# Gated attention with a mixture of experts: the gate weight loaded third and squared ahead of the exponentials, half two's attention behind them

## The chip, the cores and the metric

The kernel runs on one core of one Trainium2 chip. The metric is the device time of one execution in microseconds; the profile's span goes from the first to the last instruction of that execution.

## The reference

The input x has 4 batches of 256 rows with 256 features (1024 rows), the context 4 × 256 rows of 64.

```python
kv = k_v @ W_k.T + b_k
out = einsum('bij,bjd->bid', layernorm(x), kv)
sim = einsum('bid,bjd->bij', out, kv) * 256 ** -0.5
sim = (sim - mean(sim)) * rsqrt(var(sim) + 1e-6) * ln_gamma + ln_beta
x = x + tanh(g_xattn) * softmax(sim)
h = layernorm(x)
top2 of h @ router_w; softmax over the two
combined = sum over the two of score * (silu(h @ w1g[e]) * (h @ w1u[e])) @ w2[e]
shared = (silu(h @ w_gate) * (h @ w_up)) @ w_down
x = x + tanh(g_ffn) * (combined + shared)
```

There are 8 experts of inner width 512, and the shared part has inner width 1024.

## The kernel before

**Tiles.** The 1024 rows are 8 tiles of 128 (`NT`); tiles 0 to 3 are half one, 4 to 7 half two (`HT` = 4), and a half holds two batches. Each engine has its own program and own queue, written out by hand; semaphores tie them together. An instruction that waits holds everything behind it on its engine.

**Attention.** SyncE issues the loads on one queue (lines 313 to 328): context and key weight, then for each half transposed x (`xT_sb`) and x (`x_sb`), then gate weight and up weight of the shared part (`raws`), the first two experts and the down weight. VectorE centres the context (`centre`, line 514). TensorE computes centred values (`values`), keys (`keys`), the context rows (`ctx_rows`: values times x, two batches of a half) and the similarities (`similarity`), each tile in half a bank. ScalarE copies the results out of the banks (`values`, `keys`, `rows_out`, lines 923 to 940). VectorE takes mean and variance of half one's similarities (`sim_stats`), the inverse root by a bit trick and three Newton steps (`rsqrt`, line 451, eleven linked instructions, each of which waits for the one before), scales them by gamma and takes the row's extreme with beta (`scored`, `largest` in `softmax_in`). ScalarE takes the exponentials with their sums (`exponentials`, line 952), VectorE weighs them and adds x (`weights`, `attended`). For half two the variance comes from squares that ScalarE sums (`ssim`, line 963).

**The shared part's weights** are split in two f16 parts. ScalarE squares each whole weight with a sum (`shared_square`), TensorE adds the sums over the partitions (`norm_shared`), VectorE makes a power of two of it (`shared_exponent`, `shared_scale`), ScalarE writes the high part by halves (`shared_high`) and VectorE the low part by quarters (`shared_low`). h is split in the same way: TensorE transposes it (`trans_h`, banks 5 and 4), ScalarE writes the high part (`hT_high`) and an f32 copy for the router (`hT_copy`), VectorE the low part (`hT_low`).

**The shared part** is a list of slots: for each half eight up chunks (`("up", hf, c)`) and four down tiles. An up chunk is twelve matmuls of 128x512, six into a gate bank and six into an up bank; three bank pairs (`G_BANK`, `U_BANK`, `turn`) take turns, and for half one only two of them from the fourth chunk on. ScalarE takes silu (line 1025), VectorE the product (`shared_product`, line 651) and, for down tiles, the sum into x (line 833). Other work hangs on slots by number: `steps_before` and `steps_after` on VectorE (lines 784 to 810) and ScalarE (line 999), and the router, the second transposes, prefix and table on TensorE. Half two's second chunk waits for the fourth sum of half one:

```python
if hf and c in (1, 2):
    pe.wait_ge(sum_ready, HT)
```

**Warm-up matmuls** (`warm_up(n, bank)`, line 1066) work on zeros and their results are not used: 13 at the start, 10 behind the gate weight's norm, 12 behind half one's exponentials, 8 behind half one's transposes.

**Experts.** Behind the slots come 23 blocks of 128 gathered rows with one expert each: GpSimd gathers, SyncE transposes by DMA, TensorE multiplies (lines 1180, 1188, 1198, 1201), GpSimd adds the rows into the output. Nothing in this part is changed.

## Time and profile before

| what | us |
|---|---|
| median of 3 runs | 223.77 |
| lowest and highest | 222.91, 226.28 |
| the profiled execution's own time | 222.81 |
| its span | 221.0 |
| TensorE busy | 204.7 |
| VectorE busy | 158.1 |
| ScalarE busy | 129.7 |
| mean granted TensorE clock | 0.987 |

The busy times are of the span. A granted clock of 1.00 is 2.4 GHz, 0.50 is 1.2 GHz. Matmuls overlap, so the start of the next one, not the listed length, gives the rate. Where a row has a bracket, it says how long the engine was idle before that instruction and what ended the idle time.

### The profile page before, as it was taken

The numbers are of one execution on the slowest core, as the hardware profiler recorded it, in microseconds if no ns is written. First come the engines' busy times: TensorE is split into PE (matmuls) and PEld (weight loads), VectorE is DVE, ScalarE is ACT, GpSimd is POOL, SyncE is SP. The second block draws the span as 40 slices with busy tenths as digits, with TensorE's granted clock in tenths as the row PEclk, the third lists the DMA queues.
The fourth block names the chain that finished last, engine by engine and source line by source line (L and its number), as shares of the span: only waits on it lengthen the run. The fifth ranks groups of instructions, "written<-read, shape, count | busy, mean of one in ns | idle before, by whom it ended". The sixth has DMA issues, their size and how long they took to land.

```text
span 221.0 us, 4145 instructions
## 1 busy us (share of the span) xinstructions
PE 204.7 (93%) x1156; PEld 127.4 (58%) x1156; DVE 158.1 (72%) x471; ACT 129.7 (59%) x216; POOL 66.6 (30%) x69
## 2 busy tenths in 40 slices
PE   7998579999999989999999999999999999999960
PEld 2564233364798634557776676556656766665640
DVE  2679899997589899699338778878786764444440
ACT  2237929637896084629197888788875344344420
POOL 6000000000000000056102366737086858535432
PEclk9999699999999999999999999999999999999998
DMA  6999900000221620249825888979748586554233
GB/s 175 309 429 423 373 7 0 0 1 3 95 96 28 259 95 0 46 191 217 264 93 154 262 164 247 183 156 266 100 80 119 92 129 89 90 98 49 24 33 43
DMA packets 21896, 30.32 MB, mean 137 GB/s; under 512 B 13778, under 2 KB 17234, under 8 KB 20466
## 3 DMA queue, kind: packets, MB, share of 16 engines
q1 hardware_dynamic: 17312, 23.75, 34.3%
q0 software_dynamic: 4416, 6.03, 19.6%
q10 hardware_dynamic: 146, 0.27, 0.5%
q8 instruction: 11, 0.18, 0.3%
q14 instruction: 11, 0.09, 0.2%
HBM read 21.39 MB, written 5.64 MB: 122 GB/s over the span
## 4 chain that ended last, share of the span: by engine, by line
PE 69%; DVE 23%; ACT 2%; issue 2%; POOLq 1%; DVEq 0%
PE bank L1180 26%; PE bank L1198 8%; PE bank L1251 7%; PE bank L1201 4%; PE bank L1188 4%; PE bank L1235 4%; PE bank L1237 4%; PE bank L1236 4%; PE bank L1069 3%; DVE wsl L591 2%; DVE w1l L492 2%; DVE early L651 2%; PE bank L1138 2%; DVE mid L548 1%; DVE w2l L497 1%
## 5 line engine op out<-in xcount | busy, mean ns | idle before, releaser
L401 POOL DMA_INDIRECT mid<-h_rows,rows x23 | 25.7, 1116 | 111.1 <-DVE rows L766 91.2
L1180 PE MATMUL bank<-w1h,mid 128*128 x184 | 59.0, 379 | 0.0
L426 POOL DMA_INDIRECT out_rows<-early,rows x23 | 37.2, 1617 | 38.4 <-DMA out_rows<-early,rows 29.4
L1180 PE MATMUL bank<-w1l,mid 128*128 x92 | 34.9, 379 | 0.0
L815 DVE SCALAR_TENSOR_TENSOR xT_sb<-bank,act_e,sg 128x512 f32<-128x512 f32 x23 | 17.3, 750 | 20.7 <-PE bank L1180 20.7
L1251 PE MATMUL bank<-wd_sb,early 128*128 128x256 f32 x128 | 29.0, 382 | 0.4 <-DVE early L651 0.4
L1180 PEld LDWEIGHTS bank<-w1h,mid 128*128 128x128 f16 x184 | 18.4, 100 | 18.5
L1251 PEld LDWEIGHTS bank<-wd_sb,early 128*128 128x128 f32 x128 | 24.0, 190 | 4.6 <-DVE early L651 1.3
L997 ACT ACTIVATE sg<-bank,silu_e 128x512 f32<-128x512 f32 x23 | 15.8, 687 | 18.0 <-PE bank L1180 18.0
L1235 PE MATMUL bank<-hTh,wsh 128*128 128x512 f16 x64 | 24.3, 379 | 1.9 <-DVE x_sb L833 0.8
L1237 PE MATMUL bank<-hTh,wsl 128*128 128x512 f16 x64 | 24.2, 379 | 0.0
L1236 PE MATMUL bank<-hTl,wsh 128*128 128x512 f16 x64 | 24.2, 379 | 0.0
L1040 ACT ACTIVATE early<-bank,y_f 128x256 f32<-128x256 f32 x23 | 10.8, 468 | 20.4 <-PE bank L1201 19.2
L1198 PE MATMUL bank<-w2h,early 128*128 x88 | 20.5, 273 | 0.2 <-DVE early L845 0.2
L1198 PE MATMUL bank<-w2l,early 128*128 x88 | 20.5, 273 | 0.0
L492 DVE SCALAR_TENSOR_TENSOR w1l<-stage,wscale,w1h 128x1024 f16<-128x1024 f32 x16 | 20.3, 1276 | 0.0
L901 ACT ACTIVATE w1h<-stage,wscale 128x1024 f16<-128x1024 f32 x16 | 17.4, 1138 | 2.1 <-DVE wscale L472 2.1
L845 DVE SCALAR_TENSOR_TENSOR early<-early,bank 128x512 f16<-128x512 f16 x22 | 15.1, 685 | 3.7 <-ACT early L1032 3.4
L891 ACT ACTIVATE w1h<-stage 128x1024 f16<-128x1024 f32 x16 | 16.7, 1045 | 0.0
L855 DVE SCALAR_TENSOR_TENSOR early<-bank,y_f,early 128x256 f32<-128x256 f32 x23 | 11.0, 479 | 7.1 <-ACT early L1040 7.1
L1069 PE MATMUL bank<-warm 128*128 128x512 bf16 x43 | 14.0, 492 | 1.3 <-DVE warm L512 1.3
L1032 ACT ACTIVATE early<-bank 128x512 f16<-128x512 f32 x22 | 13.1, 597 | 3.0 <-issue 2.0
(212 smaller groups left out, 323.3 us busy)
## 6 DMA issues: line engine op xcount, KB each, us to landing
stage<-in_w SPq DMA_DIRECT2D x8, 1024.0 KB, 5.2
stage<-in_w SPq DMA_DIRECT2D x8, 512.0 KB, 5.6
xT_sb<-in_xT SPq DMA_DIRECT2D x2, 512.0 KB, 6.9
x_sb<-in_x SPq DMA_DIRECT2D x2, 512.0 KB, 8.2
w1l<-in_wg SPq DMA_DIRECT2D x1, 1024.0 KB, 10.8
w1l<-in_wu SPq DMA_DIRECT2D x1, 1024.0 KB, 12.6
wd_sb<-in_wd SPq DMA_DIRECT2D x1, 1024.0 KB, 19.4
h_rows<-w2l SPq DMA_DIRECT2D x2, 512.0 KB, 2.6
```

Of the source, the lines that this page charges most:

```text
L401: pool.indirect_dma_start(out=xg[b % NX], out_offset=None, in_=h_dram, in_offset=bass.IndirectOffsetOnAxis(ap=rows[:, b:b + 1], axis=0)).t ...
L426: pool.indirect_dma_start(out=out, out_offset=bass.IndirectOffsetOnAxis(ap=rows[:, b:b + 1], axis=0), in_=ysb[b % 3], in_offset=None, comp ...
L492: dve.scalar_tensor_tensor(w1l[:, e, k, :], stage[:, e % 2, k * F2:(k + 1) * F2], wscale[:, e, 0:1], w1h[:, e, k, :], ALU.mult, ALU.subtra ...
L815: dve.scalar_tensor_tensor(act[:, :], bank[2][:, :], act_e[:, bass.ds(e, 1)], sg, ALU.mult, ALU.mult).then_inc(act_ready, 1)
L901: se.activation(w1h[:, e, k, :], stage[:, e % 2, k * F2:(k + 1) * F2], ACT.Copy, scale=wscale[:, e, 0:1]).then_inc(high1_ready, 1)
L1069: pe.matmul(bank[b][:, :], warm[:, 0:P], warm[:, :], start=True, stop=True)
L1180: last = pe.matmul(bank[(0, 2)[side]][:, :], x_[s][:, k * P:(k + 1) * P], w_[:, bass.ds(e, 1), k, side * F:(side + 1) * F].rearrange("p a ...
L1198: pe.matmul(y[:, 0:D], aTh[:, c * P:(c + 1) * P], w_[:, bass.ds(e, 1), c, :].rearrange("p a d -> p (a d)"), start=(c == 0 and w_ is w2h), ...
L1235: pe.matmul(b[:, :], wh_, hTh[:, k, cols], start=(k == 0), stop=False)
L1236: pe.matmul(b[:, :], wh_, hTl[:, k, cols], start=False, stop=False)
L1237: last = pe.matmul(b[:, :], wl_, hTh[:, k, cols], start=False, stop=(k == KC - 1))
L1251: last = pe.matmul(bank[Y_BANK[n_down % 3]][:, 0:D], saT[:, m, c * P:(c + 1) * P], wd_sb[:, m, :], start=(m == 0), stop=(m == SC - 1))
```

## The change

The loads: the gate weight is issued third of the large ones, ahead of half two's xT and x. ScalarE: the gate weight's square stands ahead of tanh and of half one's exponentials; half two's value and key copies, its context rows' copy and its squares stand behind them. The variance of tiles 0 and 1 now comes from ScalarE's squares, that of tiles 2 and 3 from VectorE's statistics as before. TensorE computes keys ahead of values, half two's context rows and similarities behind the gate weight's norm; 8 warm-ups instead of 13 at the start, and the 12 and the 8 later ones are left out. `rsqrt` has eight linked instructions instead of eleven. Half two's x statistics stand behind half one's softmax. The gate and up scales move into the second root and between the normed tiles. The first up chunk (`first_up`) takes its matmuls in an order in which the high part of h comes first. The first four chunks of half one have a bank pair each. Half two's h is normed by ScalarE (`normed_here`, slot 5) instead of VectorE. `shared_low(3)` comes ahead of the second root, and `slots` behind the fourth sum.

```diff
-    MAGIC = float(0x5F3759DF)
+    MAGIC = float(0x5F1FFFF9)
+    ROOT_A, ROOT_B = 2.38924456, 0.7044272181454303
+    CUBE = 0.375 * ROOT_B
+    CUBE_ROOT = CUBE ** 0.5
...
+G_BANK, U_BANK, Y_BANK = (0, 1, 3, 5), (2, 7, 4, 6), (7, 4, 3)
...
+    return c % 3 if hf else c if c < 4 else (c + 1) % 2
...
+    return sg_first if not hf and c == 2 else sgs[min(turn(hf, c), 2)]
...
-    for hf in range(2):
-        sp.dma_start(xT_sb[:, :, hf * 512:(hf + 1) * 512], xT[hf]).then_inc(xT_in[hf], 16)
-        sp.dma_start(x_sb[:, hf * HT:(hf + 1) * HT, :], x[:, hf * HT:(hf + 1) * HT, :]).then_inc(x_in[hf], 16)
+    sp.dma_start(xT_sb[:, :, 0:512], xT[0]).then_inc(xT_in[0], 16)
+    sp.dma_start(x_sb[:, 0:HT, :], x[:, 0:HT, :]).then_inc(x_in[0], 16)
     sp.dma_start(raws[:, 0:NS].rearrange("p (k f) -> p k f", k=KC), wg).then_inc(wg_in, 16)
+    sp.dma_start(xT_sb[:, :, 512:], xT[1]).then_inc(xT_in[1], 16)
+    sp.dma_start(x_sb[:, HT:, :], x[:, HT:, :]).then_inc(x_in[1], 16)
     sp.dma_start(raws[:, NS:].rearrange("p (k f) -> p k f", k=KC), wu).then_inc(wu_in, 16)
...
-        link(dve.tensor_scalar(y.bitcast(i32), v.bitcast(i32), 1, None, ALU.logical_shift_right), between)
-        link(dve.tensor_scalar(y.bitcast(i32), y.bitcast(i32), -1.0, MAGIC, ALU.mult, ALU.add), between)
-        for n in range(3):
...
+        link(dve.tensor_scalar(y.bitcast(i32), v.bitcast(i32), -0.5, MAGIC, ALU.mult, ALU.add), between)
+        link(dve.tensor_tensor(p, y, y, ALU.mult), between)
+        if negative:
+            link(dve.scalar_tensor_tensor(q, p, 1.0, v, ALU.mult, ALU.mult), between)
+            link(dve.scalar_tensor_tensor(y, q, ROOT_A, y, ALU.subtract, ALU.mult), between)
+        else:
+            link(dve.scalar_tensor_tensor(q, p, -1.0, v, ALU.mult, ALU.mult), between)
+            link(dve.scalar_tensor_tensor(y, q, ROOT_A, y, ALU.add, ALU.mult), between)
+        link(dve.tensor_tensor(p, y, y, ALU.mult), between)
+        link(dve.scalar_tensor_tensor(q, p, CUBE_ROOT * ROOT_B ** 2, v, ALU.mult, ALU.mult), between)
+        link(dve.scalar_tensor_tensor(q, q, -10.0 / 3.0 * CUBE_ROOT, q, ALU.add, ALU.mult), between)
+        link(dve.scalar_tensor_tensor(to, q, 5.0 * CUBE, y, ALU.add, ALU.mult), between)
...
+    dve.wait_ge(gate_in, 16)
+    mark(dve.tensor_scalar(bet_sb, bet_sb, -1.0, None, ALU.mult))
...
-    dve.wait_ge(gate_in, 16)
-    link(dve.tensor_scalar(bet_sb, bet_sb, -1.0, None, ALU.mult))
-    for t in range(HT):
+    for t in range(2, HT):
         mark(sim_stats(t))
     settle()
-    for t in range(HT):
+    for t in range(2, HT):
         last = dve.bn_aggr(mvs[:, t, :], stats[:, t, :])
     link(last)
-    link(dve.tensor_tensor(var[:, 0:HT], mvs[:, 0:HT, 1], cvar[:, 0:HT], ALU.add))
+    mark(dve.tensor_tensor(var[:, 2:HT], mvs[:, 2:HT, 1], cvar[:, 2:HT], ALU.add))
+    dve.wait_ge(ssim_ready, 2)
+    link(dve.scalar_tensor_tensor(var[:, 0:2], ssim[:, 0:2], 1.0 / TB, cvar[:, 0:2], ALU.mult, ALU.add))
+    rsqrt(rs[:, 0:HT], var[:, 0:HT], 0, HT, negative=True)
+    softmax_in(0, HT)
     dve.wait_ge(x_in[1], 16)
-    between = [x_stats(t) for t in range(HT, NT)]
-    rsqrt(rs[:, 0:HT], var[:, 0:HT], 0, HT, between, negative=True)
-    assert not between
-    softmax_in(0, HT)
+    for t in range(HT, NT):
+        x_stats(t)()
+    settle()
     x_variance(HT, NT)
-    shared_exponent(0)()
-    settle()
-    shared_scale(0)()
     weights(0, HT)
     for t in range(HT):
         attended(t)()
-    shared_exponent(1)()
     for t in range(HT):
         stats_of(t)
     settle()
-    shared_scale(1)()
-    settle()
     norm_variance(0, HT)
-    dve.wait_ge(ssim_ready, HT)
+    dve.wait_ge(ssim_ready, NT - 2)
     link(dve.scalar_tensor_tensor(var[:, HT:NT], ssim[:, HT:NT], 1.0 / TB, cvar[:, HT:NT], ALU.mult, ALU.add))
-    rsqrt(rh[:, :], var[:, :], 0, NT)
+    def idle():
+        pass
+    rsqrt(rh[:, :], var[:, :], 0, NT, [idle, idle, idle, shared_exponent(0), idle, shared_scale(0)])
     norm_offset(0, HT)
-    link(dve.tensor_scalar(rs[:, HT:NT], rh[:, HT:NT], -1.0, None, ALU.mult))
...
+    def normed(tiles):
+        dve.wait_ge(rh_ready, 1)
+        for t in tiles:
...
-    normed(0)
+    normed(range(0, 2))
+    shared_exponent(1)()
+    mark(dve.tensor_scalar(rs[:, HT:NT], rh[:, HT:NT], -1.0, None, ALU.mult))
+    normed(range(2, 3))
+    settle()
+    shared_scale(1)()
+    normed(range(3, 4))
     shared_low(0)
     hT_low(0)
     shared_low(1)
...
-        11: [starts, slots],
+        11: [starts],
...
-        0: [second_stats],
-        2: [second_factor],
-        3: [lambda: normed(1)],
-        4: [lambda: shared_low(3)],
+        1: [second_stats],
+        2: [lambda: shared_low(3)],
+        4: [second_factor],
...
-        11: [lambda: scale_of(1)],
+        11: [slots, lambda: scale_of(1)],
...
+    def rows_out(b):
+        se.wait_ge(oT_done, b + 1)
+        se.activation(oT_sb[:, b * TB:(b + 1) * TB], bank[3 + b][0:C, 0:TB], ACT.Copy).then_inc(oT_ready, 1)
...
+    def rows_out_last():
+        se.wait_ge(oT_done, 3)
+        se.activation(oT_sb[:, 512:2 * 512], bank[4][0:C, :], ACT.Copy).then_inc(oT_ready, 1)
...
+    def sim_squares(a, b):
+        for t in range(a, b):
+            se.wait_ge(sim_done, t // 2 + 1)
+            se.activation(z_sb[:, t, :], sim_of(t), ACT.Square, accum_out=ssim[:, t:t + 1]).then_inc(ssim_ready, 1)
+    mean_key(0)
     values(0)
     keys(0)
     rows_out(0)
-    values(1)
-    keys(1)
     rows_out(1)
+    sim_squares(0, 2)
+    shared_square(0)
     se.wait_ge(gate_in, 16)
     se.activation(tanhs[:, :], gates, ACT.Tanh).then_inc(tanh_ready, 1)
-    shared_square(0)
...
     exponentials(0, HT)
+    values(1)
+    mean_key(1)
+    keys(1)
+    rows_out_last()
+    sim_squares(HT, NT)
     shared_square(1)
-    for t in range(HT, NT):
-        if t % 2 == 0:
-            se.wait_ge(sim_done, t // 2 + 1)
-        se.activation(z_sb[:, t, :], sim_of(t), ACT.Square, accum_out=ssim[:, t:t + 1]).then_inc(ssim_ready, 1)
     for m in range(2):
         shared_high(m, 0)
...
+    def normed_here():
+        se.wait_ge(x1_ready, NT)
+        se.wait_ge(sact_ready, 3)
+        se.wait_ge(rh_ready, 2)
+        for t in range(HT, NT):
+            se.activation(h_sb[:, t, :], x_sb[:, t, :], ACT.Identity, scale=rh[:, t:t + 1], bias=offh[:, t:t + 1]).then_inc(h_too_ready, 1)
...
     hT_high(0)
-    hT_copy(0)
     for m in range(2):
         shared_high(m, 1)
+    hT_copy(0)
     exponentials(HT, NT)
...
-        5: [lambda: square2(0)],
+        5: [lambda: square2(0), normed_here],
...
+            if not hf and c == 3:
+                se.wait_ge(x1_ready, NT)
...
-    warm_up(13, 7)
+    warm_up(8, 7)
...
+    def mean_key(hf):
+        pe.wait_ge(ctxc_ready, hf + 1)
...
+        if b == 2:
+            pe.wait_ge(oT_ready, 2)
+        o = bank[(3, 4, 4, 4)[b]][0:C, b // 3 * TB:(b // 3 + 1) * TB]
...
-        if b % 2:
+        if b != 2:
             last.then_inc(oT_done, 1)
...
-        pe.wait_ge(oT_ready, t // HT + 1)
+        pe.wait_ge(oT_ready, min(t // 2, 2) + 1)
...
     pe.wait_ge(ctx_in, 16)
-    values(0)
     pe.wait_ge(bk_in, 16)
     pe.wait_ge(ones_row, 1)
     keys(0)
+    mean_key(0)
+    values(0)
     for b in range(2):
         ctx_rows(b)
-    values(1)
     for t in range(HT):
         similarity(t)
+    values(1)
     keys(1)
-    for b in range(2, 4):
-        ctx_rows(b)
-    for t in range(HT, NT):
-        similarity(t)
+    mean_key(1)
...
-                pe.wait_ge(sact_ready, 3)
-            pe.wait_ge(h_ready, hf * HT + t + 1)
+                pe.wait_ge(sact_ready, 4)
+            pe.wait_ge(h_too_ready if hf else h_ready, t + 1)
...
     norm_shared(0)
+    for b in range(2, 4):
+        ctx_rows(b)
+    for t in range(HT, NT):
+        similarity(t)
     warm_up(10, 7)
     pe.wait_ge(scales_ready, 1)
     norm_shared(1)
-    pe.wait_ge(exp_ready, HT)
-    warm_up(12, 7)
     trans_h(0)
-    warm_up(8, 7)
+    def first_up():
+        gate, up = bank[G_BANK[0]][:, :], bank[U_BANK[0]][:, :]
+        for m, b in ((0, gate), (1, up)):
+            for k in range(KC):
+                pe.wait_ge(hTh_ready, k + 1)
+                pe.wait_ge(highs_ready, m + 1)
+                pe.matmul(b, wsh[:, m, k, 0:P], hTh[:, k, 0:512], start=(k == 0), stop=False)
+            pe.wait_ge(lows_ready, m + 1)
+            for k in range(KC):
+                pe.matmul(b, wsl[:, m, k, 0:P], hTh[:, k, 0:512], start=False, stop=False)
+        for k in range(KC):
+            pe.wait_ge(hTl_ready, k + 1)
+            for m, b in ((0, gate), (1, up)):
+                last = pe.matmul(b, wsh[:, m, k, 0:P], hTl[:, k, 0:512], start=False, stop=(k == KC - 1))
+        last.then_inc(sup_done, 1)
...
-            if hf == 0 and c % 2 == 0:
+            if hf == 0 and c == 3:
+                pe.wait_ge(z_ready, NT)
+            if hf == 0 and c in (2, 4, 6):
...
-            if n_up in (0, SC):
+            if n_up == SC:
                 pe.wait_ge(hTl_ready, KC * (hf + 1))
...
-            for m, b in ((0, bank[G_BANK[turn(hf, c)]]), (1, bank[U_BANK[turn(hf, c)]])):
+            if n_up == 0:
+                first_up()
+            for m, b in () if n_up == 0 else ((0, bank[G_BANK[turn(hf, c)]]), (1, bank[U_BANK[turn(hf, c)]])):
```

## Rows read from the trace of the kernel before

**Rows 1.** The chain of waits in the page, share of the span by engine:

```profile
PE 69%; DVE 23%; ACT 2%; issue 2%; POOLq 1%; DVEq 0%
```

**Rows 2.** Order of time on TensorE: start us, us, instruction, in brackets idle before:

```profile
34.21 0.38 PE L1235 MATMUL bank<-hTh,wsh 128*128 128x512 f16 x1 [0.45 <-DVE hTl L631]
...
36.79 0.38 PE L1235 MATMUL bank<-hTh,wsh 128*128 128x512 f16 x1
...
42.43 0.39 PE L1235 MATMUL bank<-hTh,wsh 128*128 128x512 f16 x1 [0.29 <-DVE early L651]
...
52.46 0.38 PE L1235 MATMUL bank<-hTh,wsh 128*128 128x512 f16 x1 [0.39 <-DVE wsl L591]
...
78.32 0.39 PE L1235 MATMUL bank<-hTh,wsh 128*128 128x512 f16 x1 [0.77 <-DVE x_sb L833]
```

**Rows 3.** Order of time on SyncE's queue, and the page's DMA issues:

```profile
4.01 0.60 SPq L317 DMA_DIRECT2D w1l<-in_wg  x1
...
4.65 0.65 SPq L318 DMA_DIRECT2D w1l<-in_wu  x1
...
w1l<-in_wg SPq DMA_DIRECT2D x1, 1024.0 KB, 10.8
...
w1l<-in_wu SPq DMA_DIRECT2D x1, 1024.0 KB, 12.6
```

**Rows 4.** Order of time on TensorE, first 14 us:

```profile
6.93 1.24 PE L1078 MATMUL bank<-early 64*128 64x64 f32 x8
...
9.09 1.92 PE L1093 MATMUL bank<-xT_sb,kvc_sb 128*64 128x256 f32 x8
...
11.89 1.94 PE L1101 MATMUL bank<-early 64*128 64x256 f32 x8
```

**Rows 5.** Order of time on VectorE:

```profile
5.54 0.61 DVE L519 TENSOR_SCALAR early<-early,cmean 64x256 f32<-64x256 f32 x2
...
13.07 1.56 DVE L545 BATCH_NORM_STATS2 stats<-bank 128x6 f32<-128x256 f32 x4 [1.12 <-PE bank L1101]
...
15.27 0.17 DVE L454 TENSOR_SCALAR r_y<-var 128x4 int32<-128x4 int32 x1
...
18.78 0.88 DVE L548 SCALAR_TENSOR_TENSOR mid<-bank,rs,params 128x256 f32<-128x256 f32 x2
...
25.30 1.40 DVE L574 BATCH_NORM_STATS2 stats<-x_sb 128x6 f32<-128x256 f32 x4
...
30.16 1.38 DVE L637 TENSOR_SCALAR xT_sb<-x_sb,rh,offh 128x256 f32<-128x256 f32 x4
...
32.78 1.28 DVE L631 SCALAR_TENSOR_TENSOR hTl<-bank,hTh 128x512 f16<-128x512 f32 x2
```

**Rows 6.** Order of time on ScalarE:

```profile
8.21 0.38 ACT L935 ACTIVATE kvc_sb<-bank 128x256 f32<-128x256 f32 x1 [5.16 <-PE bank L1078]
...
16.71 0.59 ACT L940 ACTIVATE early<-bank 64x512 f32<-64x512 f32 x1 [0.75 <-PE bank L1093]
...
17.30 1.90 ACT L911 ACTIVATE wsh<-w1l 128x2048 f16<-128x2048 f32 x1
...
22.41 0.19 ACT L955 ACTIVATION_READ_ACCUMULATOR mid<-mid,nmax 128x1 f32 x1
...
25.82 2.25 ACT L918 ACTIVATE wsh<-w1l,wscale_s 128x1024 f16<-128x1024 f32 x2
```

**Rows 7.** TensorE's stop, and stretches with each engine's busy time (x count), PEclk, DMA:

```profile
24.63 0.56 PE L1123 MATMUL bank<-sumsq_s,ones 128*128 128x1 f32 x2 [2.67 <-ACT wsh L911]
...
24.50:27.50 3.00, 2.87 (x8) 1.31 (x9) 2.47 (x14) 3.00 (x10) 0.00 (x0) 0.50 0.88 336
...
29.10:30.60 1.50, 0.01 (x1) 0.00 (x0) 1.33 (x8) 0.00 (x0) 0.00 (x0) 1.00 0.00 0
```

**Rows 8.** Order of time on VectorE ahead of the fourth sum:

```profile
76.36 0.36 DVE L721 TENSOR_TENSOR mid<-hot_e,pre 128x64 f32<-128x64 f32 x2
...
77.78 0.48 DVE L833 SCALAR_TENSOR_TENSOR x_sb<-bank,tanhs,x_sb 128x256 f32<-128x256 f32 x1
```

More of the change, by code:

```diff
@@ L251, in gated_attention_moe @@
         SIM_BANK = (0, 1, 3, 6)
[L252 removed]
+        G_BANK, U_BANK, Y_BANK = (0, 1, 3, 5), (2, 7, 4, 6), (7, 4, 3)
         def turn(hf, c):
[L256 removed]
+            return c % 3 if hf else c if c < 4 else (c + 1) % 2
         def gate_out(hf, c):
[L259 removed]
+            return sg_first if not hf and c == 2 else sgs[min(turn(hf, c), 2)]
         def used(hf, c):
[L263 to L265 removed]
+            taken = [n for n in range(c) if turn(hf, n) == turn(hf, c)]
+            return max(taken) + hf * SC + 1 if taken else None
         def sim_of(t):
@@ L926, in keys @@
                 se.activation(kmean[:, b:b + 2], bank[6][0:C, b:b + 2], ACT.Copy).then_inc(kmean_ready, 1)
+            def keys(hf):
+                b = hf * 2
                 se.wait_ge(kmean_ready, hf + 1)
```

32 lines of the change are left out of this document (6 added, 26 removed).

## The prediction

> **What bounds the kernel now.** I read the chain of waits first: TensorE has 69% of it and VectorE 23% [rows 1]. In the order of time it changes hands. Up to 34.21 us it runs through VectorE and ScalarE; from then on TensorE works nearly without a break. So the order of time on TensorE came next [rows 2]. An up chunk is twelve matmuls, 36.79 − 34.21 = 2.58 us. The first chunk starts when the last low part of h is written. Later TensorE stops three times: ahead of the fourth chunk (42.43, where 36.79 + 2 × 2.58 = 41.95 was possible: 0.48), ahead of the seventh (52.46: bracket 0.39, about 0.5 with the modelled end of the matmul before it) and ahead of half two's second chunk (78.32: bracket 0.77, in the same way 0.9). Behind that it follows its own queue. The time is therefore "when does the first up chunk end", plus these stops. An earlier end there moves everything behind it, since every later transfer waits for the kernel's own results.
>
> **The transfers.** The gate weight is issued at 4.01 and lands 10.8 us later, at 14.8; the up weight, issued at 4.65, lands 12.6 later, at 17.25 [rows 3]. That is 2.4 us for 1 MB, in the order of issue. Put third, the gate weight overtakes two halves (xT and x) of 1 MB together, and lands at 14.8 − 2.4 = 12.4; the second x half lands in its place at 14.8. Upper bound: as long under way as now, from the issue place at about 2.8 on, 13.6.
>
> **Up to half one's softmax.** The context is centred at 5.54 + 0.61 = 6.15 [rows 5]. With five warm-ups fewer and the keys put ahead, TensorE is free then. From there: values 1.24 (now at 6.93), 7.45; ScalarE's copy 0.38 [rows 6], 7.9; context rows 1.92, 9.8; similarities 1.94, 11.7 [rows 4]. Now they end at 11.89 + 1.94 = 13.83. The copy of the context rows, 0.59 now, is split in two, and only the second batch's lies between the second context rows and its similarities, beside the first batch's. Then VectorE: two statistics instead of four (0.8, half of 1.56), 0.64 for average and variance as now (13.07 + 1.56 to 15.27), and the root. That took 15.27 to 18.78 = 3.51 us with four statistics of 0.35 between, so 0.2 for each of eleven steps [rows 5]. Eight steps are 1.6. Softmax starts at 11.7 + 0.8 + 0.6 + 1.6 = 14.7 instead of 18.78: 4.1 earlier. ScalarE's square of the gate weight, 1.9 and 0.1 for its sum [rows 6], runs from 12.4 to 14.4. The first exponential wants ScalarE at 15.95 (softmax start plus the 1.25 that scaling and maximum take). So the square is hidden, with 1.4 us to spare behind tanh. Now the last exponential's sum ends at 22.60 [rows 6]; with 4.1 less, 18.5.
>
> **The price: half two's attention.** Values, keys, two context rows, their copy, four similarities and four squares of half two now come behind 18.5. The value copy ends at 18.9. Two context rows are 1.92, four similarities 1.94 [rows 4], the copy between them 0.59 [rows 6]. But TensorE has by then stood since about 14.7. Now it stands for 2.67 us up to 24.63, and the granted clock is 0.50 (the 1.2 GHz level) over 24.5 to 27.5, with 2.9 us of work in it [rows 7]. So I let the context rows run at 1.2 GHz, 3.5 us, end 22.4 (at 2.4 GHz: 20.8). Copy to 23.0, similarities at 2.4 GHz again to 24.9 (at 1.2 GHz: 26.6), last two squares to 25.6. VectorE alone would be there sooner: now it is 25.30 + 1.40 − 18.78 = 7.9 us from the start of softmax to the end of the statistics [rows 5]; less 0.8 for a wait and the gate weight's scale that go, plus 1.4 and 0.1 for half two's x statistics that come in, plus 0.6 for the variance, from 14.7 on: 23.9. VectorE gets a new wait of 1.7 for ScalarE's squares; its whole queue stands behind it, and ScalarE's too stands behind the row copy.
>
> **To the end of the first up chunk.** VectorE: 25.6, variance 0.2, eight steps 1.6, offset 0.2: 27.6; four normed tiles 1.38 [rows 5], with the up weight's exponent and scale between them (done at 29.0): 29.3. ScalarE: square of the up weight to 27.6, first high part to 28.7 (two take 2.25 [rows 6]); the second waits for the scale, 29.0 to 30.1; high parts of h to 30.7 and 31.2. TensorE: first matmul at 30.7, seven more from 31.2 to 32.7. VectorE: low part of the up weight to 30.8, of h to 31.4 and 32.05 (two take 1.28 [rows 5]). The last four matmuls end at 33.6; now the chunk ends at 36.79. That is 3.2 earlier.
>
> **The clock there.** The twelve and the eight warm-up matmuls are gone. From the end of the ten (27.0) to 30.7 TensorE has one norm and eight transposes. In the trace an idle 1.5 us (29.1 to 30.6) leaves the clock at 1.00, an idle 2.67 lets it fall [rows 7]. Here no gap is over 1.5, but the sparse stretch is 3.7 long. Bounds: nothing, or 3.1 us at 1.2 GHz, which hold 7 matmuls of 0.43, the other five at 0.215: end 34.95, 1.35 later. I take the middle, 0.7, as neither row is nearer. The Trainium skill, page "TensorE: Matmul & The Clock Gate", section "Part 4: PE-mode transpose", says that transposes do not count as TensorE activity the way matmuls do. By that rule the sum loses the whole 1.35; no row here shows transposes alone. It is part of rival two.
>
> **Behind it.** The fourth bank pair removes the stop of 0.48: the fourth chunk can start at 33.6 + 0.7 + 2 × 2.58 = 39.5, and it waits only for half two's scores, read by about 36. The low part of the last weight quarter moves ahead of the second root: −0.5 for the seventh chunk. The slots moved behind the fourth sum take 77.78 − 76.36 = 1.42 us [rows 8] out of the way of the sum that TensorE waits for: −0.9, all of that stop. The 1.42 then stand before expert 1's scale; bounds nothing or, if all of it came back, +0.5; I take nothing, as TensorE's next products are two chunks away. New on ScalarE: four norms of half two, each like the 0.38 copy, in the row before silu seven; half two's transposes may wait for them 0 to 1.5, by my schedule 0.2. The remaining waits (extra semaphore, sums taken from squares instead of statistics) I take at nothing beyond the steps counted.
>
> **Sum.** −3.2 + 0.7 − 0.48 − 0.5 − 0.9 + 0.2 = −4.2. The profiled execution took 222.81 (span 221.0), so 218.6. The median of the three runs, 223.77, lies 0.96 above it; I put half of that on: 219.1 us.
>
> **Rivals.**
> 1. The clock stays at its upper level. The context rows end 1.6 sooner, then VectorE's own 23.9 and ScalarE's chain leave 1.25 of it, and the first chunk loses nothing (0.7): 219.1 − 1.95 = 217.1. For it speaks that the page gives 0.987 as the mean clock, one fall in 221 us; against it, that TensorE stands 4 us here where 2.67 were enough.
> 2. The clock is low in both places: similarities at 1.2 GHz (+1.7) and the whole 1.35 at the first chunk (+0.65): 219.1 + 2.35 = 221.4. For it: the removed warm-ups, and the transposes. Against it: 3.5 us of work in the context rows come ahead of the similarities, and 3 us were enough for the rise at 27.5 to 28.
> 3. The gain is lost on half two's side: square, four norms and silu seven stand in one row on ScalarE, and the transposes, with the eighth chunk behind them, wait 1.5 instead of 0.2: 220.4. For it: these steps lie between two chunks of 2.58 us. Against it: only VectorE's second root, some 3 us earlier, is their other condition.
> 4. Slower than before: the gate weight blocks ScalarE. Its square stands in the queue ahead of all exponentials. Should the requests be served side by side, each us of landing after 13.9 is one on the path. The 4.7 against the median are eaten from a landing at 18.6 on; a landing at 20 gives 219.1 + 6.1 = 225.2. Against it: the landings above are in order and 2.4 us apart.
>
> **Numbers.** My case 0.45 (own range 218.0 to 220.3), rival one 0.17, two 0.25, three 0.09, four 0.04. Two per cent of the median are 4.5 us, about what a measurement of this kernel can tell from no change. Faster by more is under 219.3: rival one and six tenths of my case, 0.44. Slower by more is over 228.2, half of rival four: 0.02. The range, 216.3 to 222.4, goes from below rival one to above rival two and leaves out the upper end of rival three's and all of rival four's.
>
> **What would show it.** Softmax of half one at 14.7; the gate weight's square over before 15.9; granted clock 0.50 under the context rows at 19 to 22; half two's squares over at 25.6 and VectorE idle about 1.7 ahead of that variance; first up matmul at 30.7, chunk over between 33.6 and 35; no stop ahead of the fourth and seventh chunk and of half two's second. It is wrong where the first chunk ends after 36, or where it ends at 34 and the span doesn't follow.

## The result and the profile after the change

Predicted were 219.1 us (216.3 to 222.4). Measured, over 20 runs each: median 223.5 after the change (219.51 to 227.98), 222.94 before it (222.33 to 226.28). The ratio of the two is 0.9927, interval 0.9900 to 0.9953, within 2% of no change; it is taken without the slow executions, those more than 1.5% above the fastest of their kernel, and 12 of the changed kernel's 20 are such. So the spread is itself the finding: the changed kernel's executions lie over 8 us, and 18 of the kernel before's 20 over 1.5. The median is outside the range, 4.4 us above the forecast.

The profiled execution took 220.82 us (span 219.0), against 222.81 (221.0) before and 218.6 forecast for it. The page's head, its clock row and the shares of its chain of waits, which stand beside [rows 1]:

```profile
span 219.0 us, 4090 instructions
...
PEclk9796799999999999999999999999999999999997
...
PE 79%; DVE 9%; ACT 5%; DMA 2%; issue 1%; POOLq 1%; DVEq 0%
```

VectorE's share of the chain went from 23% to 9%, so what the change does to the order of work, it does. But the clock row has two dips in its first five slices (27 us); before, it had one. In the order of time on TensorE (start us, us, instruction; in brackets idle before it), beside [rows 2, 4, 7]:

```profile
1.28 3.44 PE L1100 MATMUL bank<-warm 128*128 128x512 bf16 x8 [1.28 <-DVE warm L517]
4.89 1.07 PE L1113 MATMUL bank<-early 65*64 65x512 f32 x2 [0.17 <-DMA early<-in_ctx_w]
...
6.65 1.10 PE L1109 MATMUL bank<-early 64*128 64x64 f32 x8
8.22 3.42 PE L1129 MATMUL bank<-xT_sb,kvc_sb 128*64 128x256 f32 x8 [0.47 <-ACT kvc_sb L947]
11.58 1.99 PE L1137 MATMUL bank<-early 64*128 64x256 f32 x8
...
20.74 3.67 PE L1129 MATMUL bank<-xT_sb,kvc_sb 128*64 128x256 f32 x8 [4.78 <-ACT kvc_sb L947]
25.10 1.99 PE L1137 MATMUL bank<-early 64*128 64x256 f32 x8 [0.68 <-ACT early L956]
...
33.13 0.88 PE L1260 MATMUL bank<-hTh,wsh 128*128 128x512 f16 x2 [0.85 <-ACT hTh L999]
...
36.00 0.38 PE L1292 MATMUL bank<-hTh,wsh 128*128 128x512 f16 x1
...
53.24 1.79 PE L1183 MATMUL bank<-ident,xT_sb 128*128 128x128 f32 x8
```

The same eight matmuls of L1129 and L1093 that take 1.92 at 2.4 GHz [rows 4] take 3.42 here, and 3.67 at half two's, behind an idle 4.78. The stretches of those two, and the one from the ten warm-ups to the first up matmul (each engine's busy time with its count, granted clock, DMA share, GB/s):

```profile
8.00:11.00 3.00, 2.78 (x7) 1.61 (x8) 1.97 (x10) 1.26 (x4) 0.00 (x0) 0.50 0.99 403
18.60:24.40 5.80, 3.66 (x8) 1.67 (x8) 5.63 (x23) 2.84 (x10) 0.00 (x0) 0.50 1.02 429
28.00:33.20 5.20, 3.41 (x18) 1.57 (x15) 4.64 (x23) 4.65 (x6) 0.00 (x0) 1.00 0.02 3
```

The second low stretch was forecast, the first wasn't. In the third the clock is full: in this execution the 0.7 us that the sum set aside there was not spent. ScalarE and VectorE, beside [rows 5, 6]; first ScalarE (the gate weight's square, half one's first exponential, half two's four norms), then VectorE (half one's statistics, softmax, half two's variance):

```profile
13.47 1.91 ACT L920 ACTIVATE wsh<-w1l 128x2048 f16<-128x2048 f32 x1
...
17.86 0.51 ACT L976 ACTIVATE mid<-mid,nmax 128x256 f32<-128x256 f32 x1 [2.30 <-DVE nmax L558]
...
52.47 2.06 ACT L994 ACTIVATE xT_sb<-x_sb,offh,rh 128x256 f32<-128x256 f32 x4
```

```profile
13.68 0.76 DVE L551 BATCH_NORM_STATS2 stats<-bank 128x6 f32<-128x256 f32 x2 [3.04 <-PE bank L1137]
...
16.61 0.88 DVE L554 SCALAR_TENSOR_TENSOR mid<-bank,rs,params 128x256 f32<-128x256 f32 x2
...
28.07 0.16 DVE L624 SCALAR_TENSOR_TENSOR var<-ssim,cvar 128x4 f32<-128x4 f32 x1 [2.38 <-ACT mid L961]
```

The square is over 2.5 us ahead of the exponential, which waits for VectorE and not for it. Softmax starts at 16.61: 2.2 earlier than before, where 4.1 were forecast.

The account of the profiled execution, by the start of a chunk, in us earlier than before [rows 2]:

- first up chunk over: 36.79 → 36.00, 0.79 (forecast 2.5, clock charge included)
- fourth chunk: 42.43 → 41.18, 1.25; the stop ahead of it is gone
- seventh: 52.46 → 50.65, 1.81; that stop is gone too
- eighth: 56.06 → 55.01, 1.05; the transposes ahead of it lose 0.76
- half two's second: 78.32 → 76.34, 1.98; its stop is gone, and the span follows: 2.0

So behind the first chunk the sum holds (1.2 more by the end, 1.7 forecast, the difference being the transposes). What is missing lies ahead of it: the chunk was forecast over at 34.3 and is over 1.7 later, since VectorE begins half two's variance at 28.07 and not at 25.6, 2.5 late, less the 0.7 not spent. Another 2.7 lie between this execution and the median.

### The profile page after: what moved, and what is told of

The parts are those of the page before. It is cut to its first block, busy times and chain, and to the rows that moved or that the text cites. A ratio compares the mean times of both kernels' runs of the same rounds, so it can differ in the third digit from the quotient of the medians.

```text
span 219.0 us, 4090 instructions
## 1 busy us (share of the span) xinstructions
PE 200.6 (92%) x1131; PEld 126.0 (58%) x1131; DVE 154.1 (70%) x455; ACT 131.7 (60%) x225; POOL 69.2 (32%) x69
## 4 chain that ended last, share of the span: by engine, by line
PE 79%; DVE 9%; ACT 5%; DMA 2%; issue 1%; POOLq 1%; DVEq 0%
PE bank L1214 27%; PE bank L1309 11%; PE bank L1232 9%; PE bank L1235 4%; PE bank L1222 4%; PE bank L1292 4%; PE bank L1294 4%; PE bank L1293 4%; PE bank L1129 3%; DMA early<-in_ctx_w 2%; PE bank L1137 2%; PE bank L1172 2%; DVE early L661 1%; ACT xT_sb L994 1%; POOLq L57 1%
## 5 line engine op out<-in xcount | busy, mean ns | idle before, releaser
L404 POOL DMA_INDIRECT mid<-h_rows,rows x23 | 27.0, 1173 | 108.7 <-DVE rows L776 89.2
L429 POOL DMA_INDIRECT out_rows<-early,rows x23 | 38.5, 1674 | 35.8 <-DMA out_rows<-early,rows 27.5
L1294 PE MATMUL bank<-hTh,wsl 128*128 128x512 f16 x60 | 22.7, 379 | 0.0
L1293 PE MATMUL bank<-hTl,wsh 128*128 128x512 f16 x60 | 22.7, 379 | 0.0
L1292 PE MATMUL bank<-hTh,wsh 128*128 128x512 f16 x60 | 22.7, 379 | 0.0
L1214 PEld LDWEIGHTS bank<-w1l,mid 128*128 128x128 f16 x92 | 9.0, 98 | 7.9
```

Of the source, the lines that this page charges most:

```text
L404: pool.indirect_dma_start(out=xg[b % NX], out_offset=None, in_=h_dram, in_offset=bass.IndirectOffsetOnAxis(ap=rows[:, b:b + 1], axis=0)).t ...
L429: pool.indirect_dma_start(out=out, out_offset=bass.IndirectOffsetOnAxis(ap=rows[:, b:b + 1], axis=0), in_=ysb[b % 3], in_offset=None, comp ...
L1214: last = pe.matmul(bank[(0, 2)[side]][:, :], x_[s][:, k * P:(k + 1) * P], w_[:, bass.ds(e, 1), k, side * F:(side + 1) * F].rearrange("p a ...
L1292: pe.matmul(b[:, :], wh_, hTh[:, k, cols], start=(k == 0), stop=False)
L1293: pe.matmul(b[:, :], wh_, hTl[:, k, cols], start=False, stop=False)
L1294: last = pe.matmul(b[:, :], wl_, hTh[:, k, cols], start=False, stop=(k == KC - 1))
```

## The experiments

`before` in this section is the kernel before, measured on the same chip beside the variants. The figures are the median, the range in parentheses, then the ratio to `before` with its 95% interval in square brackets, where there is one. Each variant has one traced execution. Four theories stood at first. A: the two idle places in the head (for the context's landing, for the value copy) let the clock fall, and filling them brings it back. The others put the loss to the idle ahead of half two's context rows, to a later step, or to the count of warm-ups at the start.

**Filling the head, or more warm-ups, or the second stop.** e1 and e2, on the changed kernel:

```diff
             keys(0)
+            warm_up(2, 7)
             mean_key(0)
             values(0)
+            warm_up(2, 7)
```
```diff
-            warm_up(8, 7)
+            warm_up(13, 7)
```

> The changed kernel plus two warm-up matmuls in each of TensorE's two short stops of the head (behind the first keys, behind the first values). Theory A (the head lost its time to the clock: five warm-ups fewer and two stops of 0.5 us let it fall at 7.9 us): granted clock 1.00 up to 16 us, the first eight context-row matmuls take 1.9 instead of 3.42 us, softmax of half one starts at about 15.2 instead of 16.61, and the first up chunk ends some 1.4 us earlier, 34.6 instead of 36.0; span about 217.6. Rival B (the order of keys, values and copies is the slow part): softmax start stays at 16.4 to 16.6, span at 219. If the clock's fall comes from TensorE's small matmuls and not from its stops, it falls here too and the span stays at 219.

> The changed kernel with 13 warm-ups at the start, as before, instead of 8. TensorE gets to the keys 2.2 us later (7.0 instead of 4.9). Theory A: the clock stays at 1.00 through the head, context rows take 1.9, and are over at about 11.1, no later than the 11.64 of the changed kernel although they start later; softmax starts at about 16.1; span 218.5. Rival B (order, not clock): everything behind the keys comes up to 1.5 us later, softmax at 18, span 220.5.

e3 fills the 4.8 us ahead of half two's context rows; e4 is e1 and e3 together:

```diff
             norm_shared(0)
+            pe.wait_ge(oT_ready, 2)
+            warm_up(20, 4)
             for b in range(2, 4):
                 ctx_rows(b)
```

> The changed kernel plus 20 warm-up matmuls (4.3 us) in TensorE's stop of 4.8 us ahead of half two's context rows. Theory A (half two's context rows are on the path and slow by the clock): they take 1.9 instead of 3.67 us, VectorE's stop ahead of the second variance shrinks from 2.38 to about 0.7, first up matmul about 1.5 earlier; first chunk ends at 34.5, span 217.5. Rival C (VectorE or ScalarE bounds this stretch anyway): the stop shrinks but the first up matmul moves by less than 0.5.

> Both fillings together. Theory A: the two gains add, since the head moves all that follows it: first chunk ends at 33.0 to 33.3, span about 216.2, ratio to the kernel before 0.978 to 0.982, and the runs lie closer together than those of the changed kernel, which went from 219.5 to 228.0, if that spread comes from where the clock falls. Rival: the spread stays as wide, then it has another cause, and the gain is under 2 us against the changed kernel.

Measured (before: 223.06, 222.08 to 226.79): e1 223.9 (223.4 to 227.36), ratio 1.004 [1.0001, 1.0078]; e2 223.06 (220.49 to 224.93), 0.9945 [0.9902, 0.9989]; e3 222.28 (221.17 to 226.01), 0.993 [0.9893, 0.9968]; e4 223.13 (217.98 to 224.29, four runs). None moves the median by what its theory wanted. The traces say why. e1 (the traced execution is its slowest, 227.36), order of time on TensorE, and below it three stretches of it:

```profile
1.27 3.60 PE L1100 MATMUL bank<-warm 128*128 128x512 bf16 x8 [1.27 <-DVE warm L517]
5.43 1.97 PE L1113 MATMUL bank<-early 65*64 65x512 f32 x2 [0.56 <-DMA early<-in_ctx_w]
...
11.47 3.67 PE L1129 MATMUL bank<-xT_sb,kvc_sb 128*64 128x256 f32 x8
15.07 3.78 PE L1137 MATMUL bank<-early 64*128 64x256 f32 x8
...
26.02 3.67 PE L1129 MATMUL bank<-xT_sb,kvc_sb 128*64 128x256 f32 x8 [3.05 <-ACT kvc_sb L947]
30.38 1.99 PE L1137 MATMUL bank<-early 64*128 64x256 f32 x8 [0.68 <-ACT early L956]
```
```profile
5.40:11.00 5.60, 5.57 (x16) 2.62 (x16) 4.90 (x18) 0.56 (x3) 0.00 (x0) 1.00 1.03 413
11.00:18.00 7.00, 7.00 (x17) 4.02 (x16) 0.00 (x0) 2.28 (x9) 0.00 (x0) 1.00 1.03 424
18.00:26.00 8.00, 4.98 (x16) 3.33 (x15) 6.66 (x30) 4.59 (x14) 0.00 (x0) 1.00 1.02 416
```

Everything up to 29.7 us runs at 1.2 GHz: the keys 1.97 instead of 1.07, the context rows 3.67 instead of 1.92, the similarities 3.78 instead of 1.94. Work issued one piece behind the other from 5.4 to 23.0 didn't lift it, so filled stops don't bring back a level that hasn't been reached, and as the whole cause A falls. What fillings do once the level is there, this run doesn't show; those with thirteen warm-ups do. And the granted-clock column is 1.00 all the while, so in this head only durations tell the level. Read by durations, the warm-ups at the start begin 0.43 us apart, at 1.2 GHz, in every profile of this study; before the change thirteen of them, started at 1.27, fill 5.73 us up to the values at 6.93, and the context rows run at full clock [rows 4]. The prediction took five of them away at no price.

e2, thirteen warm-ups and nothing else, has the head at full clock and loses the time behind it:

```profile
9.16 1.94 PE L1129 MATMUL bank<-xT_sb,kvc_sb 128*64 128x256 f32 x8 [0.47 <-ACT kvc_sb L947]
...
20.20 3.68 PE L1129 MATMUL bank<-xT_sb,kvc_sb 128*64 128x256 f32 x8 [4.59 <-ACT kvc_sb L947]
24.56 3.78 PE L1137 MATMUL bank<-early 64*128 64x256 f32 x8 [0.68 <-ACT early L956]
28.27 4.24 PE L1100 MATMUL bank<-warm 128*128 128x512 bf16 x10
```

Half two's similarities take 3.78 instead of the changed kernel's 1.99 and the ten warm-ups 4.24 instead of 2.33, at a granted clock of 0.50 over 20.0 to 32.0. The first up matmul comes at 34.99, later than the changed kernel's 33.13 although softmax starts 0.5 earlier, at 16.07.

**Is it the count?** Theory D: the clock is low when the kernel starts, and eight warm-ups leave its rise in the head to chance. e5 is the kernel before with nothing changed but its thirteen warm-ups made eight:

> The kernel before with 8 warm-ups at the start instead of 13, nothing else. New theory D: in every profile the warm-ups take 634 ns each at 1.2 GHz, so the head begins at the low level and the level rises only while TensorE works densely; 8 warm-ups (3.4 us) end before that, 13 (5.6 us) mostly don't. Then this kernel, whose values would start at 6.2 instead of 6.93, has runs in which values, keys and context rows go at 1.2 GHz: its runs spread over more than 3 us and its median is no better, 222.5 to 225. Rival E (the number does nothing in the old order, only the new order's stops lower the clock): 0.3 to 0.7 us faster than the kernel before in the median, with the same spread.

Measured 226.79 (224.89 to 231.24), before 222.83: ratio 1.0113 [1.0033, 1.0194], and by the medians 4 us. Its lowest run lies above six of the seven of before. The order of time on TensorE in its slowest execution, 231.24, the only one traced, beside [rows 4]:

```profile
1.27 3.27 PE L1069 MATMUL bank<-warm 128*128 128x512 bf16 x8 [1.27 <-DVE warm L512]
6.65 1.17 PE L1078 MATMUL bank<-early 64*128 64x64 f32 x8 [2.11 <-DVE early L519]
7.76 1.97 PE L1082 MATMUL bank<-early 65*64 65x512 f32 x2
...
9.70 3.65 PE L1093 MATMUL bank<-xT_sb,kvc_sb 128*64 128x256 f32 x8
...
15.04 3.73 PE L1101 MATMUL bank<-early 64*128 64x256 f32 x8
```

D holds for the count: the loss and its spread appear in the kernel before with that one number changed. The way there is not quite the one expected. In this execution the level is reached: the values run in 1.17, as before the change (1.24). Then it is lost: the keys behind them take 1.97, and the granted clock is 0.95 over 5.5 to 7.7 and 0.50 over 7.7 to 20. Ahead of the values TensorE waits 2.11 us for the centred context; thirteen warm-ups last until it is there [rows 4, 5].

**Thirteen warm-ups and fillings together.** e9: thirteen, and e3's twenty fillings. e10: e1's fillings as well. e11: e10 with the gate weight's transfer put back behind xT and x:

```diff
-            sp.dma_start(raws[:, 0:NS].rearrange("p (k f) -> p k f", k=KC), wg).then_inc(wg_in, 16)
             sp.dma_start(xT_sb[:, :, 512:], xT[1]).then_inc(xT_in[1], 16)
             sp.dma_start(x_sb[:, HT:, :], x[:, HT:, :]).then_inc(x_in[1], 16)
+            sp.dma_start(raws[:, 0:NS].rearrange("p (k f) -> p k f", k=KC), wg).then_inc(wg_in, 16)
```

> The changed kernel with 13 warm-ups at the start and 20 in the stop ahead of half two's context rows. Theory D: both places keep the clock; context rows of half one and of half two 1.9 each in the profile, first up chunk ends at 33.5 to 34, median 217.5 to 219, ratio 0.978 to 0.985, most runs within 1.5 us. If only the second place mattered it would be no better than the kernel with that filling alone (median 222.28). Rival E: as the kernel with 13 warm-ups alone, 222 to 223.

> The same with two more warm-ups in each of the two short stops of the head. Theory D: as with 13 and 20, or up to 0.5 us slower where the four fillings are in the way at the low level, and a narrower spread, since the stops of 0.4 and 0.5 us are gone. If the stops let the clock fall, this kernel is the better of the two by its median, by 0.5 us or more.

> All fillings, with the gate weight issued behind half two's xT and x again, as in the kernel before. The gate weight landed at 11.1 in the changed kernel's profile; it would land near 13.5 to 14.8, its square end at 15.5 to 16.8, and the first exponential wants ScalarE at about 15.5 to 16. Theory: 0 to 0.8 us slower than all fillings, since the square moves past the start of the exponentials; rival (the load order does nothing here): the same within 0.3.

Measured: e9 219.95 (218.21 to 220.55), 0.9824 [0.9744, 0.9905]; e10 220.52 (219.25 to 222.18), 0.9857 [0.9771, 0.9943]; e11 222.18 (219.8 to 223.33), 0.9898 [0.9788, 1.0008]. With thirteen warm-ups and the fillings the change is worth 2.9 and 2.3 us by the medians (e9, e10), and their four runs each lie over 2.3 and 2.9. The load order: in e11 the gate weight's square waits for its data and starts at 13.90, yet the first exponential starts at 17.50, in e10 at 17.57. So up to softmax that part of the change is worth nothing that shows. e11's fillings end late, in part because they ran slow (the trace lists 19 of the 20):

```profile
16.85 6.86 PE L1100 MATMUL bank<-warm 128*128 128x512 bf16 x19 [0.24 <-issue]
```

In e10 they begin at 16.04 and take 5.65. The 0.8 between the two starts is the load order after all: the fillings stand behind the gate weight's norm, which waits for its square. Half two's context rows start at 23.64 in e11, 3.3 after the value copy that they need. A fixed count of fillings has a price of its own when it runs slow.

**One part at a time.** e12: thirteen, and twelve fillings instead of twenty. On e12, e13 puts the moved slots back ahead of the fourth sum, e14 gives half two's norms to VectorE (in the place of ScalarE's `normed_here`; the waits for them, not shown, change with it), e15 puts the old root of eleven steps back.

```diff
-                11: [starts],
+                11: [starts, slots],
...
-                11: [slots, lambda: scale_of(1)],
+                11: [lambda: scale_of(1)],
```
```diff
-                4: [second_factor],
+                4: [second_factor, lambda: normed(range(HT, NT))],
...
-                5: [lambda: square2(0), normed_here],
+                5: [lambda: square2(0)],
```

> The changed kernel with 13 warm-ups at the start and 12 (instead of 20) ahead of half two's context rows. In two profiles the 20 ran in part at 1.2 GHz and ended 1 to 3 us after ScalarE's value copy. Theory D: 12 are enough to keep the level and are out of the way even at 1.2 GHz (5.1 us from 16.6 at the latest); median 218.5 to 220, no worse than with 20. Rival F (the stop needs the full filling): the context rows fall to 3.6 us in some runs, median above 220.5.

> Kernel with 13 and 12 warm-ups, and the slots ahead of the fourth sum again as in the kernel before. The step of the prediction that gave 0.9: the stop ahead of half two's second chunk (0.77 by its bracket) comes back, and the time grows by 0.7 to 1.0. Rival: the DVE time moved behind the sum was paid back later, then the time stays within 0.3.

> Kernel with 13 and 12 warm-ups, and half two's h normed by VectorE behind its second root again instead of by ScalarE. ScalarE's four took 2.06 us in the changed kernel, and the transposes, 0.9 us when nothing holds them, took from 53.24 to 55.01. Theory: the eighth chunk starts 0.6 to 0.8 earlier and the kernel is that much faster. Rival: VectorE's product of the sixth chunk comes later by 1.4 and takes it back, within 0.3.

> Kernel with 13 and 12 warm-ups, and the root with its eleven steps instead of eight. Three steps of 0.2 in the head and three ahead of the first chunk's scales: by the prediction's reckoning the first chunk comes 1.0 to 1.2 us later (ScalarE's chain hides a little of the second 0.6), and the time grows as much. Rival G: ScalarE's squares and weight parts set this stretch, VectorE has slack, and the growth is 0.6 (the head's part) or less.

Measured (before 223.56): e12 220.28 (218.02 to 224.35); e13 221.24 (219.25 to 224.81); e14 219.34 (217.67 to 221.08), 0.9778 [0.9713, 0.9844]; e15 224.59 (220.43 to 225.32). Four runs each with spreads of 3 to 6 us don't order parts of 0.9 us; the traces do. In e13 the stop is back, with the releaser that [rows 2] had:

```profile
79.89 0.39 PE L1294 MATMUL bank<-hTh,wsh 128*128 128x512 f16 x1 [0.77 <-DVE x_sb L842]
```

Its start is 1.15 behind the matmul before it, which is 0.93 over the usual 0.22. In e14 the transposes of half two cost less:

```profile
53.14 1.04 PE L1183 MATMUL bank<-ident,xT_sb 128*128 128x128 f32 x8
...
54.16 0.38 PE L1294 MATMUL bank<-hTh,wsh 128*128 128x512 f16 x1
```

From their start to the eighth chunk 1.02, in the changed kernel 55.01 − 53.24 = 1.77: VectorE's norms are 0.75 cheaper there. Half two's second chunk follows as early, at 75.48, so nothing of it is taken back up to there. Behind it this execution is 1.2 us longer than the changed kernel's, 0.48 of it a stop for a transpose by DMA in the experts' part at 157.03, so its span doesn't show the gain. e15's time says nothing of the root: the clock was low in its profiled execution from half two's context rows to the similarities. Twelve fillings at full clock end too early: in e13, e14 and e15 they take 2.75 and leave TensorE idle for 2.17, 2.17 and 2.76, and half two's context rows take 2.37, 3.59 and 2.88, in e13 and e15 with the similarities at 3.78 behind them.

**Fillings released in portions.** What was open: whether the 218 us of e12's two fastest executions can be had each time, and what the root is worth once the clock is steady. e16 has thirteen warm-ups, e1's fillings, e14's norms, and seventeen fillings in five portions, each released by a step of half one's softmax, so that they neither run out early nor stand in the way late:

```diff
             norm_shared(0)
+            pe.wait_ge(oT_ready, 2)
+            warm_up(4, 4)
+            pe.wait_ge(z_ready, 1)
+            warm_up(4, 4)
+            for n, count in ((1, 4), (2, 3), (3, 2)):
+                pe.wait_ge(exp_ready, n)
+                warm_up(count, 4)
             for b in range(2, 4):
                 ctx_rows(b)
```

e17 is e16 with the old root; e18 is e16 with the changed kernel's head (eight, nothing filled there).

> The changed kernel with 13 warm-ups at the start, two in each short stop of the head, 17 in the long stop in five portions, each released by a step of half one's softmax (4, 4, 4, 3, 2), and half two's h normed by VectorE. Theory D: the clock is held in both places whatever the moment of its rise; context rows of both halves 1.9 each; median 217.7 to 219.2, ratio 0.974 to 0.982, spread under 3 us. Rival: the spread of 4 us and more stays, then filling doesn't hold the clock, and the median is above 219.5.

> The same with the root's eleven steps. Prediction's reckoning: +1.0 to +1.2 us. Rival G: +0.6 or less, since ScalarE's chain hides the second root's three steps.

> The kernel with the portions and VectorE's norm, but with the changed kernel's head: 8 warm-ups and unfilled short stops. Theory D: the head is at 1.2 GHz in part or whole in most runs: median 1.5 to 4 us above the kernel with the full filling, spread over 3 us. Rival: within 0.5 us of it, then the long stop alone was the loss.

Measured (before 223.31, 222.43 to 224.98): e16 219.01 (217.74 to 219.57), 0.98 [0.9758, 0.9842]; e17 220.44 (220.03 to 222.0), 0.9879 [0.9819, 0.9939]; e18 221.03 (219.16 to 222.69), 0.9862 [0.9798, 0.9926]. e16's six executions lie within 1.8 us. Its order of time on TensorE:

```profile
1.27 4.35 PE L1100 MATMUL bank<-warm 128*128 128x512 bf16 x13 [1.27 <-DVE warm L517]
5.56 1.07 PE L1113 MATMUL bank<-early 65*64 65x512 f32 x2
...
8.89 1.94 PE L1129 MATMUL bank<-xT_sb,kvc_sb 128*64 128x256 f32 x8
10.76 1.99 PE L1137 MATMUL bank<-early 64*128 64x256 f32 x8
...
17.69 2.12 PE L1100 MATMUL bank<-warm 128*128 128x512 bf16 x9 [0.33 <-ACT mid L976]
19.92 1.94 PE L1129 MATMUL bank<-xT_sb,kvc_sb 128*64 128x256 f32 x8
...
30.58 0.88 PE L1269 MATMUL bank<-hTh,wsh 128*128 128x512 f16 x2 [0.85 <-ACT hTh L999]
...
33.45 0.38 PE L1301 MATMUL bank<-hTh,wsh 128*128 128x512 f16 x1
```

No idle in brackets stands ahead of either group of context rows, both take 1.94, and the first chunk is over at 33.45, although this execution's context landed 0.66 later than the changed kernel's did. That is 3.34 earlier than before [rows 2]. e18 undoes the head alone: keys 1.97, context rows 3.68 at 10.26, softmax at 18.89 instead of 15.79 (in its slowest execution), and the median of four runs 2.0 up, the spread 3.5. e17 undoes the root alone. From the first statistic to softmax, on VectorE, first e16, then e17:

```profile
12.86 0.76 DVE L551 BATCH_NORM_STATS2 stats<-bank 128x6 f32<-128x256 f32 x2 [2.16 <-PE bank L1137]
...
15.79 0.88 DVE L554 SCALAR_TENSOR_TENSOR mid<-bank,rs,params 128x256 f32<-128x256 f32 x2
```
```profile
13.52 0.76 DVE L549 BATCH_NORM_STATS2 stats<-bank 128x6 f32<-128x256 f32 x2 [3.10 <-PE bank L1135]
...
17.05 0.88 DVE L552 SCALAR_TENSOR_TENSOR mid<-bank,rs,params 128x256 f32<-128x256 f32 x2
```

2.93 against 3.53: 0.6 for three steps of 0.2. At the second root TensorE's idle time ahead of the transposes is 0.87 in e17 and 0.27 in e16, another 0.6, so ScalarE's chain hides none of it (rival G). Together 1.2. The medians differ by 1.4, which agrees but proves little, since the clock also differs between the two profiles.

**Three places, over all profiles.** Each profile is one execution, but together they show where the clock is lost. Half one's context rows take 1.92 or 1.94 at full clock:

| warm-ups and stops in the head | profiles | at full clock |
|---|---|---|
| eight | changed kernel, e1, e3, e4, e5, e18 | 0 of 6 |
| thirteen, new order, stops open | e2, e9, e12, e13, e14, e15 | 3 of 6 |
| thirteen, new order, stops filled | e10, e11, e16, e17 | 4 of 4 |
| thirteen, old order | kernel before | 1 of 1 |

Half two's context rows are at full clock in 0 of 3 profiles with nothing ahead of them (changed kernel, e1, e2), in 1 of 4 with twelve fillings, in 5 of 5 with twenty and in 3 of 3 with the portions. The third place is the first up chunk. From its start to the next chunk it is 2.87 or 2.88 in the changed kernel and ten variants, but 4.4 to 4.6 in e3, e10, e17 and e18; of these only e17, with its old root, has an edit in the stretch ahead of it. e10, its first matmuls and two stretches:

```profile
32.27 1.10 PE L1264 MATMUL bank<-hTh,wsh 128*128 128x512 f16 x2 [0.84 <-ACT hTh L999]
```
```profile
28.00:32.20 4.20, 2.48 (x13) 1.10 (x10) 3.83 (x19) 3.65 (x6) 0.00 (x0) 1.00 0.02 4
32.20:34.00 1.80, 1.67 (x4) 0.53 (x5) 1.80 (x4) 1.80 (x4) 0.00 (x0) 0.58 0.00 0
```

All four are among the nine profiles in which half two's context rows ran at full clock; in the six in which they ran slow or partly slow, this chunk was at full clock each time. Why, no run shows.

## Why the prediction was wrong

**The step that failed: "Up to half one's softmax".** It took the context rows at 1.92, full clock, and put the five removed warm-ups and the two stops of the new head (0.48 and 0.47 in the profile) at nothing. The context rows ran at 1.2 GHz, 3.42, and softmax began at 16.61 and not at 14.7. Of these 1.9 us, 1.5 are the clock, 0.24 the context, centred at 6.39 and not at 6.15. The remaining 0.2 are the gap ahead of the context rows and the similarities' start. e5, e18 and e16 show the cause from both sides; that the open stops have a part in it, the table above shows.

**The median.** It sits 2.7 above the profiled execution, and several executions lose up to 7 us more than this one; no case of the prediction had that. Only one execution of the changed kernel is traced, so how the rest comes about is argued from the variants. Each of the three places has a slow case in them: with keys, values and context rows at 1.2 GHz softmax starts at 18.40 (e3), 18.89 (e18) or 21.89 (e1); similarities at 1.2 GHz put 1.8 on top (e2); the first up chunk costs 1.5 to 1.7 more (e10, e18). In the changed kernel, executions with spans of 217.8 to 220.5 have mean granted clocks of 0.969 to 0.978, those of 224.1 to 224.5 have 0.928 to 0.943, the others between read 0.951 to 0.977, and one of 226.2 reads 0.988, so the mean misses part of it, as e1's column does. Thirteen warm-ups alone don't end the spread: e2's ten runs lie over 4.4. With thirteen and with twenty fillings or the portions it is 1.8 to 3.5 (e9, e10, e11, e16, e17; four to six runs each).

**Misread, behind it.** The text counted "one fall in 221 us" from a mean clock of 0.987. The column reads 1.00 at the start too, where the warm-ups run at 1.2 GHz. The duration of one warm-up in the same trace, 0.43 us from start to start, twice that of a later one, would have said so. The Trainium skill, page "TensorE: Matmul & The Clock Gate", section "What's actually happening" of Part 1, says that the default state is throttled and that activity releases it. The trace agrees: warm-ups 0.43 us apart at the start, some 0.22 among the ten at 27.02.

**Rival two: not in this execution, but in others.** "The clock is low in both places" (similarities and first chunk) gave 221.4, nearest to the median of what was priced. In the profiled execution neither holds: the similarities took 1.99, and the first chunk's stretch had a full clock over one norm and eight transposes. But the similarities took 3.78 in e2, e13 and e15, 1.8 more where it priced 1.7, and the first up chunk ran slow in e3, e10, e17 and e18, 1.5 to 1.7 more where it priced 1.35. No profile has both. Against it the prediction held that 3.5 us of work come ahead of the similarities and that 3 were enough for the rise; in e2 3.68 were not. The Trainium skill's rule on transposes (same page as in the prediction, "Part 4: PE-mode transpose") would have the clock low at the first chunk. The changed kernel's trace shows none of it (1.00 over 28.0 to 33.2); four of the fifteen profiles of the new order show such a fall, and in them transposes and stops stand side by side, so that the two can't be told apart.

**What came as reckoned.** Half two's context rows at 1.2 GHz: 3.67 for 3.5. Eight steps of the root in 1.6; the root's value again in e17. The gate weight landed at 11.1, earlier than the 12.4 put down, and its square was hidden; rival four had no ground, and e11 shows that the exponentials didn't need the new load order for it. The three stops went: 0.46, 0.56 and 0.93 for 0.48, 0.5 and 0.9, the last with its cause in e13. The 1.42 us of moved slots don't show behind them: from half two's second chunk to the end both kernels take 142.7. VectorE waits for ScalarE's squares as told, 2.38 for 1.7: both chains start late by half one's 1.9, and ScalarE's loses 0.4 more, to 27.96 for 25.6.

**Mis-sized terms.** The charge for the clock at the first chunk: 0.7, measured 0 in this execution and 1.5 to 1.7 in four variants. The transposes of half two: 0.2, measured 0.76. That term took each norm at the 0.38 of a plain copy; the norms, which read scale and bias from memory, take 2.06 for four, 0.5 each. Rival three had that mechanism at 1.5.

**With the clock held.** e16 puts the first chunk's end at 33.45, where "to the end of the first up chunk" said 33.6. Part of this is a balance: its softmax is 1.1 late against 14.7 and its context rows 1.56 faster than the 3.5 of the text. So the order of work is worth about what the sum said, but only with the warm-ups that the change took away, more behind half one's attention, and the norms back on VectorE. That the totals meet, 219.01 for 219.1, is in part luck: the sum had half two's context rows slow and a charge of 0.7 at the first chunk.

**Open.** With thirteen warm-ups and open stops the clock fell ahead of half one's context rows in three profiles of six (e9: 3.50) and not in the others (e12: 1.94), behind the same idle half microsecond; what decides isn't known. Nor is what decides at the first up chunk. What twenty fillings are worth against twelve is inside the spread. And no run held the clock without spending TensorE work on it, so its full cost in the changed kernel is known only as the distance to e16, about 4.5 us by medians not measured side by side, of which 0.75 are the norms.

## What to carry to other kernels

Warm-up matmuls belong to the work that follows them: before removing some, read the durations of the first real matmuls, and price those at both levels. Where a change opens an idle stretch on TensorE ahead of small matmuls that others wait for, fill it in portions released by the steps being waited for, since a fixed count ends too early or stands in the way. Read the matmuls behind the next sparse stretch as well, since a clock held in one place was lost in another in four profiles of nine. A median of a few runs can hide such a change; the spread over many shows it.

## What the hardware showed that was not expected

The granted-clock column can read 1.00 over a stretch that runs at the lower level: in e1 from the start to 26 us, with keys at 1.97 instead of 1.07. In that execution keys, values, context rows and similarities, issued one behind the other from 5.4 us on, stayed at 1.2 GHz throughout, and half two's context rows at 26.02 too; in e16, with five warm-ups more ahead of them, the same matmuls ran at 2.4 GHz from 5.56 on. In e2 the granted clock stayed at 0.50 from 20.0 to 32.0 while TensorE had 3.68, 3.78 and 4.24 us of work with one idle stretch of 0.68 between. And one short stop went either way: the 0.47 us ahead of the context rows left them at 3.42 in the changed kernel, where the keys and values ahead of it had run at full clock, and at 1.94 in e12.
